# Attention contexts moved by transfers from ScalarE in place of transposes on TensorE

## The diff under test

The sets `ct` and `cb` leave the side bank, and the uses that stay get other steps. Two steps after it has copied a group of contexts, ScalarE issues five transfers from SBUF to SBUF: one of 16 partitions for each head, to the head's place in `ctx_rows`, and one that collects the four rows of sums in `sums`. VectorE takes the reciprocals of the sums in four pieces. SyncE stores them to DRAM and, once that has landed, loads them back with each row repeated over 16 partitions. GpSimd multiplies the contexts by them, ScalarE makes the high part in one operation, and VectorE the low part in two. SyncE's other transfers are put in another order, and the number of kept groups is 2 in place of 6.

```diff
 STEPS = 64
 
-USES = ((3, "v", 0), (7, "ct", 0), (11, "v", 1), (15, "nm", 1), (19, "proj", 0), (23, "ct", 1), (27, "proj", 1), (31, "ct", 2),
-        (35, "nm", 0), (39, "ct", 3), (43, "proj", 2), (47, "cb", 0), (51, "cb", 1), (55, "wo", 0), (59, "wo", 1), (63, "proj", 3))
+USES = ((3, "v", 0), (11, "v", 1), (15, "nm", 1), (19, "proj", 0), (27, "proj", 1), (35, "proj", 2), (39, "nm", 0),
+        (43, "proj", 3), (51, "wo", 0), (59, "wo", 1))
 
 LATE = ("proj", "wo")
 
-SPLIT_AT = {13: 0, 14: 1}
-
-LN_AT = {58: 0, 61: 1}
-NORM_AT = {6: 0, 9: 1}
-KEPT = 6
+SPLIT_AT = {11: 0, 14: 1}
+
+INVERT_AT = {8: 0, 10: 1, 18: 2, 22: 3}
+CTX_HIGH_AT = 37
+CTX_LOW_AT = {40: 0, 46: 1}
+LN_AT = {54: 0, 62: 1}
+
+NORM_AT = {5: 0, 7: 1}
+KEPT = 2
+MOVES = 5 * 16
 
 PRESENT = {"proj": (-2, 13), "v": (-1, 14), ("nm", 0): (-1, 14), ("nm", 1): (0, 15),
-           "ct": (1, 16), "cb": (1, 16), "wo": (1, 16)}
+           "wo": (1, 16)}
 FIRST, LAST = -2, BATCH
...
-        inv = sb("inv", [P, TILES, HEADS])
-        ctx_tok = sb("ctx_tok", [P, TILES, DIM])
+
+        ctx_rows = [sb(f"ctx_rows{i}", [P, CH, SEQ]) for i in range(2)]
+        sums = [sb(f"sums{i}", [HEADS, SEQ]) for i in range(2)]
+        inv = sb("inv", [HEADS, SEQ])
+        inv_wide = sb("inv_wide", [P, CH, SEQ])
         ct_hi = sb("ct_hi", [P, CH, SEQ], F32R)
         ct_lo = sb("ct_lo", [P, CH, SEQ], F32R)
         x_res = sb("x_res", [P, TILES, DIM])
@@ -166,7 +174,12 @@
...
+            def widen(b):
+                sync.wait_ge(inv_done, b * 4 + 4)
+                sync.dma_start(inv_dram, inv[:]).then_inc(inv_saved, 16)
+                sync.wait_ge(inv_saved, b * 16 + 16)
+                for c in range(CH):
+                    sync.dma_start(inv_wide[:, c, :], inv_dram[8 * c:8 * c + 8].rearrange("h (a n) -> h a n", a=1).to_broadcast([8, HEAD_DIM, SEQ])
+                                   ).then_inc(inv_landed, 16)
+
             def slot(s, e):
                 if has_w(s):
 
@@ -279,28 +300,33 @@
                     sync.dma_start(x_res[:], x_view[s - 1]).then_inc(xres_in, 16)
                 if has_m(s):
 
-                    save(s - 1, 1, 1)
                     wait(sync, exp_full, s * STEPS)
                     load(s + 1, 1 - e, 1)
                 if has_w(s - 1):
 
                     sync.wait_ge(ln_done, s * 2 - 2)
                     sync.dma_start(y_view[s - 2], normed[:]).then_inc(y_saved, 16)
-                if has_e(s):
-                    maxima(s, e, 1)
                 if has_a(s):
                     sync.wait_ge(xt_low, s * 2 + 6)
                     if s + 3 < BATCH:
                         sync.dma_start(xt[:], xt_view[s + 3]).then_inc(x_in, 16)
+                if has_e(s):
+                    maxima(s, e, 1)
+                if has_a(s):
                     save(s, 0, 0)
+                if has_w(s):
+                    widen(s - 1)
+                if has_a(s):
                     save(s, 0, 1)
+
+                    wait(sync, exp_full, s * STEPS + STEPS // 2)
+                    load(s + 2, e, 0)
+                if has_a(s):
+                    save(s, 1, 0)
                 if has_m(s):
                     maxima(s, 1 - e, 0)
                 if has_a(s):
-
-                    wait(sync, exp_full, s * STEPS + STEPS // 2)
-                    load(s + 2, e, 0)
-                    save(s, 1, 0)
+                    save(s, 1, 1)
...
-                if kind == "ct":
-                    if i == 0:
-
-                        pe.wait_ge(ctx_kept, s * GROUPS)
-                    for g in range(GROUPS):
-                        last = nc.tensor.transpose(ps_side[:, g * P:(g + 1) * P], ctx_t[:, ((s - 1) * GROUPS + g) % KEPT, i * P:(i + 1) * P], ident[:])
-                if kind == "cb":
-                    for t in range(TILES):
-                        last = nc.tensor.transpose(ps_side[:, t * P:(t + 1) * P], ctx_tok[:, t, i * P:(i + 1) * P], ident[:])
                 if kind == "wo":
+                    pe.wait_ge(ct_low, s * 2)
...
             def keep_context(b, s, g):
                 act.wait_ge(pv_done, b * 16 + 4 * g + 4)
 
-                if g == 2 and has_w(s):
-                    act.wait_ge(side_full, used(s, "ct", 3))
-                nc.scalar.activation(ctx_t[:, (b * GROUPS + g) % KEPT, :], ps_pv[:], ACT.Copy).then_inc(ctx_kept, 1)
+                wait(act, ctx_moved[g % KEPT], (b * GROUPS + g) // KEPT * MOVES)
+                nc.scalar.activation(ctx_t[:, g % KEPT, :], ps_pv[:], ACT.Copy).then_inc(ctx_kept, 1)
+
+            def move(b, g):
+
+                act.wait_ge(ctx_kept, b * GROUPS + g + 1)
+
+
+                wait(act, ct_low, (b - 1) * 2)
+                for j in range(4):
+                    row = (4 * g + j) * HEAD_DIM % P
+                    act.dma_start(ctx_rows[b % 2][row:row + HEAD_DIM, g // 2, :],
+                                   ctx_t[32 * j:32 * j + HEAD_DIM, g % KEPT, :]).then_inc(ctx_moved[g % KEPT], 16)
+                act.dma_start(sums[b % 2][4 * g:4 * g + 4, :], ctx_t[HEAD_DIM:P:32, g % KEPT, :]).then_inc(ctx_moved[g % KEPT], 16)
+
+            def context_high(s):
+                act.wait_ge(ctx_scaled, s)
+
+                if s > 1:
+                    act.wait_ge(side_full, used(s - 1, "wo", 1))
+                nc.scalar.activation(ct_hi[:], ctx_rows[1 - s % 2][:], ACT.Copy).then_inc(ct_high, 1)
...
-                if kind == "cb":
-                    nc.scalar.activation(ct_hi[:, i], ps_side[:], ACT.Copy).then_inc(ct_high, 1)
...
@@ -478,11 +512,17 @@
                         exponential(s, e, u)
                         if u % 16 == 2 and u > 16:
                             keep_context(s, s, u // 16 - 1)
+                        if u % 16 == 4 and u > 16:
+                            move(s, u // 16 - 1)
                     if u == 2 and has_w(s):
                         keep_context(s - 1, s, GROUPS - 1)
+                    if u == 4 and has_w(s):
+                        move(s - 1, GROUPS - 1)
                     for kind, i in uses_at(s, u):
-                        if kind in ("proj", "v", "nm", "cb"):
+                        if kind in ("proj", "v", "nm"):
                             read(kind, i, s, e)
+                    if u == CTX_HIGH_AT and has_w(s):
+                        context_high(s)
                     if u in SPLIT_AT and has_a(s):
...
-                if kind == "ct":
-                    w = s - 1
-                    dve.wait_ge(side_full, used(s, kind, i))
-                    rows = ps_side[:].rearrange("p (h d) -> p h d", d=32)
-                    nc.vector.reciprocal(inv[:, i, :].rearrange("p (h a) -> p h a", a=1), rows[:, :, HEAD_DIM:HEAD_DIM + 1]).then_inc(w_part, 1)
-                    dve.wait_ge(w_part, w * 4 + i + 1)
-                    nc.vector.tensor_tensor(
-                        ctx_tok[:, i, :].rearrange("p (h d) -> p h d", d=HEAD_DIM), rows[:, :, 0:HEAD_DIM],
-                        inv[:, i, :].rearrange("p (h a) -> p h a", a=1).to_broadcast([P, HEADS, HEAD_DIM]),
-                        ALU.mult).then_inc(side_read, 1)
-                if kind == "cb":
-                    dve.wait_ge(ct_high, (s - 1) * 2 + i + 1)
-                    nc.vector.tensor_tensor(ct_lo[:, i], ps_side[:], ct_hi[:, i].bitcast(F32), ALU.subtract).then_inc(side_read, 1)
...
+            def invert(i, s):
+                if i == 0:
+                    for r in range(KEPT):
+                        dve.wait_ge(ctx_moved[r], s * GROUPS // KEPT * MOVES)
+
+                    wait(dve, inv_saved, (s - 1) * 16)
+                q = slice(i * P, (i + 1) * P)
+                nc.vector.reciprocal(inv[:, q], sums[1 - s % 2][:, q]).then_inc(inv_done, 1)
+
+            def context_low(i, s):
+                dve.wait_ge(ct_high, s)
+                nc.vector.tensor_tensor(ct_lo[:, i], ctx_rows[1 - s % 2][:, i], ct_hi[:, i].bitcast(F32), ALU.subtract).then_inc(ct_low, 1)
...
                 for u in range(STEPS):
                     if u % 2 == 0 and has_m(s):
                         row_max(s + 1, u // 2)
-                    for kind, i in uses_at(s, u - 1) if u else uses_at(s - 1, STEPS - 1):
+                    for kind, i in uses_at(s, u - 1):
                         if kind in LATE:
-                            read(kind, i, s if u else s - 1, e if u else 1 - e)
+                            read(kind, i, s, e)
                     for kind, i in uses_at(s, u):
                         if kind not in LATE and kind != "v":
                             read(kind, i, s, e)
+                    if u in INVERT_AT and has_w(s):
+                        invert(INVERT_AT[u], s)
+                    if u in CTX_LOW_AT and has_w(s):
+                        context_low(CTX_LOW_AT[u], s)
                     if u in NORM_AT and has_w(s - 1):
                         normalise(NORM_AT[u], s - 1)
...
                 pool.wait_ge(xres_in, w * 16 + 16)
```

(17 more changed lines are left out.)

## The program it belongs to

```python
q, k, v = (heads(x @ W + b) for W, b in ((Wq, bq), (Wk, bk), (Wv, bv)))   # [16, 16, 512, 16]
scores = q @ k.T / 4 + slope[h] * (key - query)
ctx = softmax(scores) @ v                                                  # back to [16, 512, 256]
x = layernorm(x + ctx @ Wo + bo)
probs = softmax(x @ Wr.T)
y = (gelu(x @ W1[7] + b1[7]) @ W2[7] + b2[7]) * probs[:, 7:8]
return layernorm(x + y)
```

## Where the time went without the edit

| what | value |
|---|---|
| time, median of 3 (lowest to highest) | 1493.67 us (1492.51 to 1496.92) |
| the profiled execution's own time | 1505.39 us |
| its span | 1503.6 us |
| TensorE matmul, busy | 1377.8 us (92%) |
| VectorE, busy | 1079.3 us (72%) |
| ScalarE, busy | 835.5 us (56%) |
| GpSimd, busy | 166.1 us (11%) |
| packets of the main DMA queue, share of 16 engines' span | 42.5% |

### One profiled run, no edit

The page is one execution under the profiler, slowest core; times in us unless marked ns, Lnnn a source line. Parts: engine busy times, 40 slices in busy tenths (PEclk is TensorE's granted clock), DMA queues, the critical chain, the costliest instruction groups (busy, mean ns, idle before and its releaser), DMA issues. The chain is left out here.

```text
span 1503.6 us, 23475 instructions
## 1 busy us (share of the span) xinstructions
PE 1377.8 (92%) x8455; PEld 821.0 (55%) x8455; DVE 1079.3 (72%) x1685; ACT 835.5 (56%) x1490; POOL 166.1 (11%) x151
## 2 busy tenths in 40 slices
PE   3688999999999999999999999988399999999997
PEld 1343443444444444434444444423389999999997
DVE  3678888888888888888888888822356565656565
ACT  1137767767767777676677676755143333433341
POOL 0000000000000000000000000000032222222222
PEclk9569999999999999999999999967599999999999
DMA  6564466555645745666466447000402121212120
GB/s 139 118 113 114 99 115 115 124 109 114 130 91 127 139 101 128 112 113 131 103 116 126 96 114 139 4 30 29 143 17 85 42 84 42 84 42 84 42 84 29
DMA packets 101860, 141.54 MB, mean 94 GB/s; under 512 B 11352, under 2 KB 55912, under 8 KB 101736
## 3 DMA queue, kind: packets, MB, share of 16 engines
q1 hardware_dynamic: 101776, 140.44, 42.5%
HBM read 89.01 MB, written 50.46 MB: 93 GB/s over the span
## 5 line engine op out<-in xcount | busy, mean ns | idle before, releaser
L516 DVE TENSOR_REDUCE mx<-ps_max 128x2 f32<-128x1024 f32 x512 | 617.0, 1219 | 131.6 <-PE ps_max L353 129.7
L435 ACT ACTIVATE probs<-ps_exp 128x512 f32<-128x512 f32 x1024 | 563.4, 595 | 214.0 <-PE ps_exp L330 213.4
L330 PE MATMUL ps_exp<-qs,ks 52*128 52x512 f32 x1024 | 400.5, 468 | 22.0 <-ACT probs L435 21.8
L353 PE MATMUL ps_max<-ks,qs 50*128 50x512 f32 x1024 | 374.4, 466 | 20.4 <-DVE mx L516 11.7
L330 PEld LDWEIGHTS ps_exp<-qs,ks 52*128 52x128 f32 x1024 | 163.4, 188 | 331.5 <-ACT probs L435 294.1
L340 PE MATMUL ps_pv<-probs,vals 128*32 128x512 f32 x2048 | 280.6, 621 | 0.9 <-ACT probs L435 0.9
L871 ACT ACTIVATE act_out<-ps,b 128x512 f32<-128x512 f32 x128 | 88.1, 688 | 182.9 <-PE ps L813 182.0
L353 PEld LDWEIGHTS ps_max<-ks,qs 50*128 50x128 f32 x1024 | 149.4, 192 | 34.1 <-DVE mx L516 21.2
L831 PE MATMUL ps<-w_hi,h_hi 128*128 128x256 f32 x512 | 148.1, 289 | 1.2 <-issue 1.1
L831 PE MATMUL ps<-w_lo,h_hi 128*128 128x256 f32 x512 | 144.3, 282 | 0.0
L831 PE MATMUL ps<-w_hi,h_lo 128*128 128x256 f32 x512 | 144.1, 281 | 0.0
(11 more groups left out here) (98 smaller groups left out, 1749.4 us busy)
## 6 DMA issues: line engine op xcount, KB each, us to landing
qs<-q_parts_dram SPq DMA_DIRECT2D x192, 128.0 KB, 4.2
ks<-k_parts_dram SPq DMA_DIRECT2D x192, 128.0 KB, 6.9
q_parts_dram<-q_parts SPq DMA_DIRECT2D x64, 256.0 KB, 6.6
k_parts_dram<-k_parts SPq DMA_DIRECT2D x64, 256.0 KB, 2.0
rows_to_turn<-attn_out SPq DMA_DIRECT2D x18, 512.0 KB, 4.7
xt<-in_inputs_turned SPq DMA_DIRECT2D x16, 512.0 KB, 4.1
x_res<-in_L_attn_inputs SPq DMA_DIRECT2D x16, 512.0 KB, 3.9
attn_out<-normed SPq DMA_DIRECT2D x16, 512.0 KB, 6.0
```

What stands on the lines that cost most here:

```text
L330: nc.tensor.matmul(ps_exp[u % 2][:], ks[e][low:low + ROWS_EXP, c, kt * P:(kt + 1) * P], qs[e][low:low + ROWS_EXP, c, :], start=True, stop= ...
L353: last = nc.tensor.matmul(ps_max[n % 2][:, odd, :], qs[e][low:low + ROWS_MAX, c, qt * P:(qt + 1) * P], ks[e][low:low + ROWS_MAX, c, :], st ...
L435: nc.scalar.activation(probs[:, u % 8, :], ps_exp[u % 2][:], ACT.Exp).then_inc(exp_done, 1)
L516: nc.vector.tensor_reduce(mx[:, c // 4, qt, :].rearrange("p (o c) -> p o c", o=2)[:, :, c % 4:c % 4 + 1], ps_max[n % 2][:], AX_X, ALU.max) ...
```

## A guess before measuring

TensorE was taken to set the attention stages' pace, in a tight ring with ScalarE; stops of 5 to 8 us against 2.5 to 4.5 us gained were netted at +2.2 us a stage, times 16: 1528 us, range 1445 to 1572.

## Timing with the edit

The kernel now needs 19.7% more time.

The changed kernel takes 1791.84 us in the median (1786.48 to 1794.19 in four runs) against 1495.3 us (1492.51 to 1503.23, four runs too) for the kernel before: a ratio of 1.1968, with a 95% interval of 1.1912 to 1.2023. It is about 297 us slower, some 18.5 us for each of the 16 batches.

What follows compares the result with a forecast made beforehand.

Steps and rivals of the forecast that it cites:

- The price of an issue: On ScalarE's queue: 0.45 to 0.6 us per transfer whatever its size, stopping exponentials 2.3 to 3 us four times a stage.
- The cost of a stop: On TensorE, when the exponentials stop: 1.3 to 2 us each time, 5 to 8 us a stage.
- the sum: Net over the attention stages: about +2.2 us a stage, times 16 stages, some +35 us, giving 1528 us.
- the slack of one step: Between TensorE and ScalarE: TensorE has one step of scores in hand, so each stop costs it 1.3 to 2 us.
- The strongest way to the other side: An issue holds ScalarE about 0.1 us, stops vanish in its idle time: about 1447 us; chance of any faster result 0.35.
- the removed transposes: On TensorE: 24 transposes fewer a stage, about 4.9 us at most, counted as a gain of 2.5 to 4.5 us.
- VectorE's wait for the sums: Before VectorE's first reciprocal: waiting for the last group's moves beside twelve loads, possibly 1 to 2 us a stage.
- The four reciprocals: On VectorE: four reciprocals over 128 columns in place of 16, allowed 1 us each.
- No large net effect on VectorE: On VectorE: eight small operations lost and four longer reciprocals gained, expected to leave no large net effect.

## Review

### Why the prediction was right in direction and far off in size

The main cause of the slowdown is that ScalarE issues five transfers in a row, four times a stage, and that each row costs TensorE a stop and then a stretch at half clock. The same five issues added to the kernel before, with nothing removed and nobody waiting for the data, took it from 1500.28 to 1750.74 us (one run): 250 us, beside the 297 us of the change. In the changed kernel with the issues moved to SyncE, 38 us of loss stayed. They went when ScalarE split the contexts five steps later, so that it no longer waited for GpSimd's scaling.

- **The price of an issue was right to within 0.05 us.** It was taken from SyncE's queue as 0.45 to 0.6 us, so that ScalarE would be held 2.3 to 3 us a group. ScalarE's issues took 0.51 to 0.64 us and a row of five 3.05 us; the next exponential began 0.05 us after the last. The exponentials stopped for 2.49 us, as the first issue ran beside one of them. The Trainium skill, Perfetto Trace Analysis, section "DMA Instruction — HWDGE (DVE, Sync)", has the issuing sequencer held until the descriptors are made and only then free for its next instruction. The trace agrees, by the 0.05 us after which ScalarE went on. In DMA: Bandwidth & Descriptors of the Trainium skill, section "Issuing engines are not separate DMA queues", the time to start a transfer is called usually small beside the transfer itself; the trace agrees for one issue, 0.51 us beside the 1.6 us in which a store of 32 KB landed. Here five in a row still decide, as each is almost as long as the 0.595 us of an exponential.
- **The cost of a stop was the step that failed.** The prediction gave each stop 1.3 to 2 us of TensorE's time, 5 to 8 us a stage. The idle part was somewhat above that: 2.01 us in one stop, and TensorE's idle time rose from 2.4 to 11.8 us a stage, of which 10.4 us are waits for exponentials. But the sum also priced every matmul behind the stop at its old duration. The granted clock fell from 1.00 to 0.50 (from 2.4 to 1.2 GHz) as TensorE came back, stayed there 7 us after one stop, and score matmuls took 0.79 us in place of 0.50. In a stage TensorE's busy time rose from 56.6 to 66.2 us although 4 us of transposes had been removed: nearly 14 us a stage that the sum did not hold. About 12 of them are the clock, by its mean of 0.85 over a stage of 78 us, an estimate. The Trainium skill, TensorE: Matmul & The Clock Gate, section "HAM oscillation — how this bites in real kernels", describes a kernel whose TensorE waits for a transfer between tiles, drops to half clock and pays that again in every tile. The trace agrees, some four times a stage; the waits on that page are 3 to 5 us, and here 2.0 us were enough.
- **Length mattered, not the total.** The prediction took a row of five as one stop and took the slack of one step off it, and that was sound. Added to the kernel before, the same twenty issues a stage, one every second step, took 1511.83 us where rows of five took 1750.74, with the clock at 1.00 in the steady stretch: an issue of 0.51 us lay beside an exponential of 0.60 us.
- **The strongest way to the other side missed too.** It had the issues at 0.1 us and the removed transposes worth 3 us a stage, for 1447 us. With the issues moved to SyncE and the split of the contexts late enough, the long stops were gone, and the kernel took 1492.85 us against 1499.79: 7 us, not some 50. The gain of 2.5 to 4.5 us a stage from the removed transposes was over-sized: TensorE lost 3.1 us of work a stage and got 1.5 us of new idle time, mostly waits for ScalarE, so that a steady stage became 1.6 us shorter. Behind the last exponential the contexts' new path cost 7 us more than the transposes.
- **VectorE's wait for the sums was named, and its size was of the right order.** It was given 1 to 2 us a stage as a risk beside the sum. VectorE waited 4.6 us, more than half of it while TensorE was at half clock; with the sums moved first and awaited alone, the kernel took 1765.37 us in place of 1791.84, 1.7 us a stage.
- **The four reciprocals** were allowed 1 us each and took 0.93 us. No large net effect on VectorE was expected, and none came: 50.6 us busy a stage before, 50.4 us with the issues on SyncE and the later split.
- **The sum did not follow its own terms.** A cost of 5 to 8 us less a gain of 2.5 to 4.5 us is 0.5 to 5.5 us a stage, with a middle of 3.0 and not the 2.2 that gave 1528 us. Its upper end gives 1582 us, and 1614 us with 2 us for the sums, above the 1572 us at which the range ended.

That is small beside the 18.5 us a stage that the change cost: every one of these terms assumed TensorE's full clock.

### What to carry to other kernels

A transfer is not free for the engine that issues it: here each held ScalarE's queue 0.5 us. Twenty a stage cost 12 us in all where they were issued one at a time, beside running exponentials, and 250 us in rows of five. So issues belong on an engine that nobody waits for, or one at a time beside operations as long as they are. Where TensorE is the pace, price a stop as its idle time and then the matmuls behind it at the clock that rows at half clock show; two microseconds of idle time cost about four in all here. And before counting removed matmuls as gain, look for the engine that is waited for next, and at the end of the pipeline, where nothing hides a longer path: 4.9 us a stage of work and waits taken off TensorE moved the time by 0.4%.

### What the runs showed that was not expected

A stop of TensorE of 2.0 us was followed by about 7 us at a granted clock of 0.50, and one of 2.27 us by 6 us at least, while waits of 0.45 to 0.63 us, several in a stage of the kernel with the issues on SyncE and the later split, left it at 1.00. ScalarE's issue of 32 KB took 0.51 us and its issue of 8 KB 0.55 us. A reciprocal of 128 columns on 16 partitions took 931 ns, where one of 16 columns on 128 partitions took 249 ns.
